# Gated cross-attention and mixture of experts: single transfers, a reordered opening, and a longer lag in chunk 0

### Which function is being tuned?

```python
x = x + tanh(g_xattn) * einsum('bsd,sod->bso', layernorm(x), ctx[itok])
n = layernorm(x)
probs = softmax(n @ router_W + router_b)           # top 3 of 15 kept: cw
shared = relu(n @ sW1 + sb1) @ sW2 + sb2
h = relu(einsum('nd,edh->neh', n, eW1) + eb1)
routed = einsum('ned,ne->nd', einsum('neh,ehd->ned', h, eW2) + eb2, cw)
x = x + tanh(g_ffn) * (shared + routed)
```

### What was edited?

One transfer replaces four for a chunk of x and for a chunk of output, and for each half of the last output. The context comes in five pieces (8, 8, 8, 4, 4 matrices) in place of four of 8, and the last bank is copied in two halves by ScalarE and VectorE. The transposes of the normalised x of chunk 0 and the product that brings x into the banks go ahead of the last two context banks. The epsilon of the first second norm is added on VectorE in place of GpSimd. The router of chunk 0 is cut in two, the statistics of chunk 1 too; two of GpSimd's weight splits, a low part and a weight split of VectorE, and a rounding of ScalarE move behind the gates of chunk 0. The fillers go from 30 to 24 and from 11 to 3. In chunk 0 the second products run six steps behind, and chunk 1 makes up for the one left over.

```diff
-    CTX_LOADS = 4
+    CTX_PIECES = [8, 8, 8, 4, 4]
+    CTX_GROUPS = [(n, j) for n, size in enumerate(CTX_PIECES) for j in range(0, size, TILES)]
+    CTX_COPIES_ACT, CTX_COPIES_DVE = 5, 4
...
-        def load_x(eng, c, qs=range(Q)):
-            for q in qs:
-                rows = x.rearrange("b (c q i) d -> c q b (i d)", q=Q, i=TILES)[c, q, :, :]
-                eng.dma_start(tiles_of(c)[32 * q:32 * q + 32, :], rows).then_inc(x_loaded[c], 16)
+        def load_x(eng, c):
+            rows = x.rearrange("b (c q i) d -> c q b (i d)", q=Q, i=TILES)[c, :, :, :]
+            eng.dma_start(tiles_of(c), rows).then_inc(x_loaded[c], 16)
+
+        def store_tiles(eng, c, i, n):
+            rows = out.rearrange("b (c q i) d -> c q b i d", q=Q, i=TILES)[c, :, :, i:i + n, :]
+            eng.dma_start(rows, out_sb[c % 2][:, i:i + n, :]).then_inc(out_stored[c % 2], 16)
...
-            load_x(sp, 0, (0, 1))
...
             def rsqrt_first(half):
-                pool.wait_ge(first_mean_var, half + 1)
-                pool.tensor_scalar(var_eps2[:, own], mean_var2[:, own, 1], EPS, None, ALU.add).then_inc(first_var_eps, 1)
...
             rsqrt1(1)
-            for n in range(2, 4):
-                lo_w1(n)
             pool.wait_ge(gates_done, 1)
-            for n in range(4, len(W1_LO_POOL)):
+            for n in range(2, len(W1_LO_POOL)):
                 lo_w1(n)
...
             def first_two():
+                router(0, range(0, 2))
                 pe.wait_ge(first_hi, 2)
...
-                router(0)
+                router(0, range(2, 4))
...
-            keep_awake(30, y_bank)
-            for m in range(CTX_BANKS):
+            keep_awake(24, y_bank)
+            for m in range(CTX_BANKS - 2):
                 transpose_ctx(m)
             transpose_xn(0)
             x_first()
+            for m in range(CTX_BANKS - 2, CTX_BANKS):
+                transpose_ctx(m)
...
-            keep_awake(11, y_bank)
+            keep_awake(3, y_bank)
...
-                    if u >= LAG:
+                    if c == 0:
+                        if u > LAG:
+                            second(0, u - LAG - 1)
+                    elif u >= LAG:
                         second(c, u - LAG)
-                    elif c > 0 and u < LAG:
+                    else:
+                        if c == 1 and u == 0:
+                            second(0, NE - LAG - 1)
                         second(c - 1, NE + u - LAG)
...
-            load_x(act, 0, (2, 3))
+            load_x(act, 0)
...
-            hi_t(0, 0)
             norm1(1, 0)
             norm1(1, 1)
             copy_gates(0)
             act.wait_ge(ctx_transposed, CTX_BANKS)
             copy_spread(0)
             copy_xnT(1)
+            hi_t(0, 0)
...
-            for q in range(Q):
-                rows = out[:, LAST * POS + TILES * q + 2:LAST * POS + TILES * q + 4, :]
-                act.dma_start(rows, out_sb[LAST % 2][32 * q:32 * q + 32, 2:4, :]).then_inc(out_stored[LAST % 2], 16)
+            store_tiles(act, LAST, 2, 2)
...
             def stats_first(half):
...
+                dve.wait_ge(first_mean_var, half + 1)
+                nc.vector.tensor_scalar(var_eps2[:, own], mean_var2[:, own, 1], EPS, None, ALU.add)\
+                  .then_inc(first_var_eps, 1)
...
-            copy_ctx(7)
+            copy_ctx(7, 2, 2)
...
             lo_first(0)
+            stats1(1, range(0, 2))
             lo_first(1)
-            stats1(1)
+            stats1(1, range(2, 4))
             means1(1)
...
             gates(0)
-            low(0, 0)
             copy_gates_first()
-            lo_w2(0)
...
+                    if c == 0 and u == 1:
+                        lo_w2(0)
+                    if c == 0 and u == 2:
+                        low(0, 0)
```

More of the change, by code:

```diff
@@ L69, in gated_moe_block @@
     PICK_ACT = 10
-    CTX_LOADS = 4
-    ROWS = NMAT * P // CTX_LOADS // P
+    CTX_PIECES = [8, 8, 8, 4, 4]
+    CTX_GROUPS = [(n, j) for n, size in enumerate(CTX_PIECES) for j in range(0, size, TILES)]
+    CTX_COPIES_ACT, CTX_COPIES_DVE = 5, 4
     BLOCK = 32
@@ L166, in gated_moe_block @@
         early = gates_all[:, :, :].rearrange("p e c -> p (e c)")
-        ctx_raw = early[:, 0:NMAT * P].rearrange("p (n j d) -> p n j d", n=CTX_LOADS, j=ROWS)
+        ctx_raw = early[:, 0:NMAT * P].rearrange("p (m d) -> p m d", m=NMAT)
         w1_raw = x_sb[:, NTILE - NE:NTILE, :]
@@ L184, in gated_moe_block @@
         w1_loaded, w2_loaded = [sem(f"w1_loaded{n}") for n in range(2)], [sem(f"w2_loaded{n}") for n in range(2)]
-        ctx_loaded = [sem(f"ctx_loaded{n}") for n in range(CTX_LOADS)]
+        ctx_loaded = [sem(f"ctx_loaded{n}") for n in range(len(CTX_PIECES))]
         x_loaded = [sem(f"x_loaded{n}") for n in range(NCHUNK)]
@@ L231, in gated_moe_block, with ctx_bank, ctx_tiles @@
         CTX_BANKS = NMAT // TILES
+        def ctx_bank(m, k):
+            return z[0] if m == CTX_BANKS - 1 and k >= 2 else z[m % Z_BANKS]
+        def ctx_tiles(m, k, tiles):
+            n, j = CTX_GROUPS[m]
+            size, a = CTX_PIECES[n], sum(CTX_PIECES[:n])
+            dst = ctxT[:, a:a + size, :].rearrange("d m o -> d (m o)").rearrange("d (p j) -> d p j", j=size)
+            src = ctx_bank(m, k)[:, :].rearrange("d (j p) -> d p j", j=TILES)
+            return dst[:, :, j + k:j + k + tiles], src[:, :, k:k + tiles]
         def gates_bank(c):
@@ L265, in gather @@
                 if c == 1:
-                    sp.wait_ge(ctx_copied_act, CTX_BANKS // 2)
-                    sp.wait_ge(ctx_copied_dve, CTX_BANKS // 2)
+                    sp.wait_ge(ctx_copied_act, CTX_COPIES_ACT)
+                    sp.wait_ge(ctx_copied_dve, CTX_COPIES_DVE)
                 for n in own:
@@ L291, in store @@
                 sp.wait_ge(out_ready, c + 1)
-                for q in range(Q):
[L293 to L296, removed]
-            load_x(sp, 0, (0, 1))
[L299 to L302, removed]
+                store_tiles(sp, c, 0, TILES)
+            for n, size in enumerate(CTX_PIECES):
+                m = sum(CTX_PIECES[:n])
+                rows = ctx_w.rearrange("m o d -> (m o) d")[m * P:(m + size) * P, :]
+                sp.dma_start(ctx_raw[:, m:m + size, :].rearrange("p j d -> p (j d)"),
+                             rows.rearrange("(p j) d -> p (j d)", j=size)).then_inc(ctx_loaded[n], 16)
             load_x(sp, 1)
@@ L346, in _ @@
             sp.wait_ge(out_ready, LAST + 1)
[L347 to L351, removed]
+            store_tiles(sp, LAST, 0, 2)
+            sp.wait_ge(out_stored[0], 16 * (NCHUNK // 2))
+            sp.wait_ge(out_stored[1], 16 * (NCHUNK // 2 + 1))
         @block.gpsimd
@@ L454, in transpose_ctx @@
             def transpose_ctx(m):
-                n, j = m * TILES // ROWS, m * TILES % ROWS
+                n, j = CTX_GROUPS[m]
                 pe.wait_ge(ctx_loaded[n], 16)
@@ L460, in transpose_ctx @@
                 for i in range(TILES):
-                    mm = nc.tensor.transpose(z[m % Z_BANKS][:, i * P:(i + 1) * P], ctx_raw[:, n, j + i, :],
+                    if m == CTX_BANKS - 1 and i == 2:
+                        pe.wait_ge(ctx_copied_act, 3)
+                    mm = nc.tensor.transpose(ctx_bank(m, i)[:, i * P:(i + 1) * P], ctx_raw[:, sum(CTX_PIECES[:n]) + j + i, :],
                                              ident[:, :])
@@ L479, in x_first @@
             def x_first():
-                pe.wait_ge(x_loaded[0], 16 * Q)
+                pe.wait_ge(x_loaded[0], 16)
                 for half in range(2):
@@ L535, in transpose_xn2, with router @@
                 mm.then_inc(xn2_transposed, 1)
-            def router(c):
+            def router(c, tiles=range(TILES)):
                 p = c % 2
                 if c == 0:
-                    pe.wait_ge(first_lo, 2)
+                    pe.wait_ge(first_lo, tiles[-1] // 2 + 1)
                     pe.wait_ge(first_added, 2)
@@ L550, in router @@
                     pe.wait_ge(out_ready, c - 2)
-                for i in range(TILES):
+                for i in tiles:
                     sl = slice(i * P, (i + 1) * P)
@@ L556, in router @@
                                           router_parts[:, 0, :], start=False, stop=True)
-                mm.then_inc(logits_done, 1)
+                if tiles[-1] == TILES - 1:
+                    mm.then_inc(logits_done, 1)
             def transpose_gates(c):
@@ L872, in hi_t, with copy_ctx @@
                 nc.scalar.activation(t_hi[n][:, :], t[n], ACT.Copy).then_inc(t_hi_made, 1)
-            def copy_ctx(m):
+            def copy_ctx(m, k=0, tiles=TILES):
                 act.wait_ge(ctx_transposed, m + 1)
[L877 to L881, removed]
+                dst, src = ctx_tiles(m, k, tiles)
+                nc.scalar.activation(dst, src, ACT.Copy).then_inc(ctx_copied_act, 1)
             def hi_w1(a, b):
@@ L897, in _ @@
             copy_ctx(0)
+            copy_ctx(2)
+            copy_ctx(4)
             act.wait_ge(scales_loaded, 32)
```

(40 more changed lines are left out.)

### Where does the old version spend its time?

One profiled execution on the slowest core, in us unless ns is written; L12 is line 12 of the kernel. 1 busy time (PEld: TensorE's weight loads), 2 busy tenths in 40 slices (PEclk: granted clock), 3 DMA queues, 4 the chain that ended last, 5 costly groups with the idle time before them and its releaser, 6 DMA issues.

```text
span 246.4 us, 4840 instructions
## 1 busy us (share of the span) xinstructions
PE 234.1 (95%) x1362; PEld 188.2 (76%) x1362; DVE 186.7 (76%) x526; ACT 138.2 (56%) x265; POOL 163.2 (66%) x181
## 2 busy tenths in 40 slices
PE   7689899889999999999999999999999999999992
PEld 7557688568878887788778887888878878877881
DVE  3588997967799588977898689966897698745551
ACT  2276756646845883468427762579346645554431
POOL 2226786848995866496848966597459764897740
PEclk9999999999999999999999999999999999999997
DMA  5893398438873599479416962395018801880101
GB/s 192 289 309 104 99 351 273 127 97 294 301 244 99 179 373 307 113 241 405 130 49 172 405 217 58 92 375 223 3 48 281 354 7 49 274 364 3 43 1 43
DMA packets 30540, 46.73 MB, mean 190 GB/s; under 512 B 4377, under 2 KB 23098, under 8 KB 28466
## 3 DMA queue, kind: packets, MB, share of 16 engines
q1 hardware_dynamic: 29936, 46.17, 55.8%
q10 hardware_dynamic: 578, 0.26, 0.5%
HBM read 36.73 MB, written 2.34 MB: 159 GB/s over the span
## 4 chain that ended last, share of the span: by engine, by line
PE 86%; DVE 6%; DMA 4%; issue 1%; SPq 1%; ACT 1%; POOL 0%; DVEq 0%; ACTq 0%
PE z L595 12%; PE y_bank L625 12%; PE y_bank L626 12%; PE y_bank L624 12%; PE z L597 11%; PE z L596 11%; DMA gates_all<-in_ctx 4%; PE att_bank L514 2%; PE att_bank L571 2%; PE att_bank L676 1%; PE flip_bank L534 1%; PE small_bank L656 1%; PE flip_bank L476 1%; PE small_bank L555 1%; PE small_bank L553 1%
## 5 line engine op out<-in xcount | busy, mean ns | idle before, releaser
L424 POOL TENSOR_TENSOR t_lo<-t_all,t_hi 128x512 fp32r<-128x512 f32 x98 | 128.1, 1319 | 48.6 <-ACT t_hi L872 47.9
L872 ACT ACTIVATE t_hi<-t_all 128x512 fp32r<-128x512 f32 x128 | 78.8, 626 | 73.7 <-DVE t_all L1151 72.4
L1151 DVE SCALAR_TENSOR_TENSOR t_all<-z,neg_b1T,gates_all 128x512 f32<-128x512 f32 x120 | 87.7, 743 | 24.6 <-PE z L597 17.1
L595 PE MATMUL z<-x_hi,w_hi 128*128 128x512 f32 x126 | 53.1, 421 | 0.0
L625 PE MATMUL y_bank<-t_hi,w_lo 128*128 128x512 f32 x128 | 50.6, 395 | 0.0
L626 PE MATMUL y_bank<-t_lo,w_hi 128*128 128x512 f32 x128 | 50.5, 394 | 0.0
L624 PE MATMUL y_bank<-t_hi,w_hi 128*128 128x512 f32 x128 | 50.4, 394 | 0.0
L597 PE MATMUL z<-x_hi,w_lo 128*128 128x512 f32 x126 | 49.8, 395 | 0.0
L596 PE MATMUL z<-x_lo,w_hi 128*128 128x512 f32 x126 | 49.5, 393 | 0.0
L1160 DVE TENSOR_TENSOR t_lo<-t_all,t_hi 128x512 fp32r<-128x512 f32 x30 | 25.2, 842 | 9.2 <-ACT t_hi L872 6.5
L625 PEld LDWEIGHTS y_bank<-t_hi,w_lo 128*128 128x128 f32 x128 | 24.1, 188 | 5.8
(11 more groups left out here) (155 smaller groups left out, 271.4 us busy)
## 6 DMA issues: line engine op xcount, KB each, us to landing
gates_all<-gates_scratch SPq DMA_DIRECT2D x16, 1024.0 KB, 7.2
ctx_of_pos<-ctxT SPq DMA_DIRECT2D x112, 64.0 KB, 2.4
gates_all<-gates_scratch SPq DMA_DIRECT2D x14, 512.0 KB, 5.1
gates_all<-gates_scratch SPq DMA_DIRECT2D x8, 768.0 KB, 8.9
gates_all<-in_ctx SPq DMA_DIRECT2D x4, 512.0 KB, 7.0
x_sb<-in_x SPq DMA_DIRECT2D x30, 64.0 KB, 2.0
out_dram<-out_sb SPq DMA_DIRECT2D x28, 64.0 KB, 1.7
x_sb<-in_L_ffn_eW SPq DMA_DIRECT2D x1, 512.0 KB, 5.0
```

The source lines that it names most:

```text
L424: pool.tensor_tensor(t_lo[n][:, :], t[n], t_hi[n][:, :].bitcast(F32), ALU.subtract).then_inc(t_lo_made_pool, 1)
L595: nc.tensor.matmul(zu, w1_hi[:, u, :], x2_hi[p][:, :], start=True, stop=False)
L872: nc.scalar.activation(t_hi[n][:, :], t[n], ACT.Copy).then_inc(t_hi_made, 1)
L1151: nc.vector.scalar_tensor_tensor(t[n], z[u % Z_BANKS][:, :], neg_b1T[:, u:u + 1], gates_all[:, u - 1, :], ALU.max, ALU.mult).then_inc(t_re ...
```

### How long did it take before?

| what | value |
|---|---|
| median of three runs | 249.95 us |
| the profiled execution: time, span | 248.19 us, 246.4 us |
| granted TensorE clock, mean | 0.995 |
| TensorE busy | 234.1 us (95%) |
| VectorE busy | 186.7 us (76%) |
| ScalarE busy | 138.2 us (56%) |
| GpSimd busy | 163.2 us (66%) |
| 70 to 242 us: TensorE busy of 172 us | 171.46 us |
| 35 to 40 us: VectorE busy of 5 us | 5.00 us |

### Did it help?

Run time went up by 4.6%.

The change made the kernel slower: 262.12 us, the median of four runs (259.98 to 264.24), against 250.07 us before. The ratio is 1.0463, with a 95% interval of 1.0386 to 1.054. The prediction was 248.0 us.

What follows compares the result with a forecast made beforehand. TensorE was taken to bound the kernel from 70 to 242 us, unchanged. Opening and chunk 0 leave 0.5 us, the end 1.2: 1.7, with fewer waits 1.9, so 249.95 to 248.0 us, range 246.0 to 249.7.

Steps and rivals of the forecast that it cites:

- saving of issue time: End: one store for four on ScalarE saves three issues of about 0.40 us each, 1.2 us.
- its worst case: Full VectorE delays chunk 1's norm and gates 2 us more, single transfers as slow as four: 251 us; slower given 0.05.
- 2.0 us early: Opening: context, statistics, GpSimd split and epsilon changes together bring chunk 0's gates to TensorE about 2.0 us earlier.
- The context's 0.5 us: Opening: smaller last pieces, earlier issue and a split last copy bring the context about 0.5 us forward, less for transposes.
- the 1.5 forecast: Opening: statistics moved out 0.4 us, GpSimd's split moved some 0.9 us, epsilon on VectorE 0.2 us.
- The part on GpSimd: Opening: without GpSimd's weight split beside it, VectorE's gate product falls from 0.67 towards 0.19 us; some 0.9 over two.
- What chunk 0 gives back: Chunk 0's loop: VectorE gets a 0.96 us weight split and 0.69 us low part; chunk 1's cross result only 0.9 earlier.
- The wait ahead of chunk 1's gates: TensorE's 2.09 us idle before 50.27 us stays, behind a router chain the change doesn't shorten.
- The lag of six costs what was forecast, 0.7 us,: After chunk 1's gates: one second product more to do, three matmuls at 0.23 us, leaving 0.5 of 1.2 us gained.

### Why was the prediction wrong?

**The main cause: x of chunk 0 comes 8 us later, because its single transfer gets only some 4 of the 16 DMA engines and stands in the queues beside the context.** The step that failed is the price of the single transfers. The prediction took them as a saving of issue time, 1.2 us at the end, and nothing else; its worst case had "the single transfers take as long as four did", and it never asked whether one would take longer. The wait for x was not in its sum at all. The transfer has its four groups of 32 rows as its outermost dimension. After the change, with nothing else under way, such loads of later chunks of x moved 100 GB/s with 26% of the 16 engines busy, and the two last stores, with the same outermost dimension, together 97 GB/s with 27%. With x in two transfers of half the size (outermost dimension 2) it was 51 GB/s and 13%, and the kernel took 279.77 us. With x in four transfers, 32 rows outermost, x came at 8.68 us in place of 13.20, and the kernel took 255.49 us in place of 262.12. In the kernel before, loading x by single transfers, chunk 0's on ScalarE's queue, was alone enough: 257.51 us against 248.84.

The Trainium skill states this rule on its page "DMA: Bandwidth & Descriptors", in the section "Why a DMA increments its semaphore by 16 and not by 1": a transfer is split over the largest number of engines, up to 16, that divides the slowest dimension (other than 1) of both its sides. By that rule it is 4 here, 2 for the halves and 16 for 32 rows (an estimate from the page), and the traces agree: 27% and 13% of 16 engines, and bursts of up to 0.9 for 32 rows.

**The place in the queues is the second half.** With four transfers all issued by ScalarE, while SyncE issued the context from 0.72 us on, x came at 8.7 us. With two of the four on SyncE's queue ahead of the context it came at 5.29 us, and the kernel took 251.98 us against 249.6. So with x and the output loaded and stored as before, 4.6% of extra time shrinks to 1.1%. The earlier issue of the context was counted as a gain; it was paid for by x. What was not run is a single transfer ahead of the context, so how the two halves add up is known only in this order. The Trainium skill says on the same page, "DMA: Bandwidth & Descriptors", in the section "Issuing engines are not separate DMA queues", that what different engines issue runs on the same 16 DMA engines and interleaves; the trace agrees, as the two last stores, on two queues, shared 27% of the engines (14.1% and 13.3%).

**How a late x becomes 12 us.** VectorE sits 10.23 us at x's statistics, and the copies of the context banks stand behind them; TensorE waits 4.54 us for a bank, and its granted clock falls to 0.50. The gates of chunk 0 come 7.5 us late (33.70 against 26.21). The prediction had them 2.0 us early. With x in four transfers they came at 29.13 us, and with two of the four ahead of the context at 26.07, so the whole delay is x's. The spans of the two profiled executions, 246.4 and 260.2 us, divide like this:

| stretch, us | before | after | more |
|---|---|---|---|
| start to the gates of chunk 0 | 26.21 | 33.70 | 7.5 |
| from there to the gates of chunk 1 | 24.06 | 26.26 | 2.2 |
| from there to the end of VectorE's last work | 192.67 | 195.37 | 2.7 |
| from there to the end | 3.46 | 4.87 | 1.4 |

The third stretch is 193.37 us with x and the output in four transfers, so 2.0 of its 2.7 us go with the single transfers too. Of these, 1.66 us is a wait before chunk 3's cross product at 81.91 us, which is gone with x in four transfers. That the slow loads held up the transfers behind them is my reading; it was not tried alone. The rest, 2.2 us in chunk 0 and 0.7 us, is the reordering and the lag, below.

**The end was forecast 1.2 us shorter and became 1.4 us longer.** The forecast was that one store in place of four saves three issues of 0.40 us. On ScalarE issuing went from 1.78 to 1.09 us:

```profile
242.97 1.78 ACTq L971 DMA_DIRECT2D out_dram<-out_sb  x4
255.36 1.09 ACTq L271 DMA_DIRECT2D out_dram<-out_sb  x1
```

That saves 0.7 us, not 1.2. And the sum left out the moving: from the end of the issue to the end of the span it is 3.75 us with single stores (260.2 - 256.45) and was 1.65 us with four (246.4 - 244.75), so 2.1 us longer.

**The opening by itself was oversized.** With x early, the gates came at 26.07 us (25.51 in another run), not 24.2. The context's 0.5 us turned into a loss: the last two banks stand behind the normalised x, so the cross product began at 15.76 us (15.19 in the other run), before at 14.73. From there to the gates it is 10.31 us in place of 11.48, so 1.17 us gained of the 1.5 forecast. The part on GpSimd was right: without the weight split beside it, VectorE's two products took 0.19 and 0.22 us, in place of 0.67 and 0.65.

**What chunk 0 gives back was undersized.** The prediction had chunk 1's cross result 0.9 us earlier where the gates were 2.0 us earlier, so 1.1 us lost behind the gates, with the weight split and the low part moved into the loop of chunk 0 at their old 0.96 and 0.69 us. They took 1.27 and 1.64 us in their new place, and the add of chunk 1's cross product began 6.91 us behind the gates, not 4.71. Where they had stood, VectorE now waits 0.74 and 0.85 us for TensorE: they had filled waits, and the copy of the spread gates begins only 0.2 us sooner behind the gates (2.23 us, before 2.41). This loss of 2.2 us shows again at the gates of chunk 1, 26.24 us behind those of chunk 0, before 24.06. It is read from the traces; the two pieces were not put back alone. The wait ahead of chunk 1's gates stayed, as forecast (2.44 us, before 2.09).

**The lag of six costs what was forecast, 0.7 us,** and nothing came back for it. From chunk 1's gates to the last VectorE work it is 193.37 us with the lag of six (x and the output in four transfers), before 192.67 us. With chunk 0 at five steps again the kernel took 251.19 us, with six 251.98; the intervals of the two overlap, so this is likely and not settled.

Added up, with x placed as before and x and the output in four transfers: the gates 0.1 us earlier, chunk 0's loop 2.2 us longer, one second product 0.7 us, so about 2.8 us more; measured 251.98 - 249.6 = 2.4 us. The profiled execution of that kernel had 4.6 us more (251.0 against 246.4): in it the clock fell to 0.56 in chunk 0, whose stretch became 28.13 us, 1.9 us more than the 26.24 and 26.26 of the profiles in which it kept its clock there.

### What carries over to other kernels?

Before merging small transfers into one, look at the outermost dimension of the merged pattern: here 4 in place of 32 took most of the DMA engines away. Compare the DMA share and the GB/s of the new transfer with the old, not just the number of issues. What a long program of VectorE or ScalarE waits for first should be first in the queues, ahead of bulk that is wanted later. And work moved off one critical stretch has to be priced where it lands, beside whatever the other engines do there, and by what it hid behind where it came from.

### What did the runs show of the hardware that was not expected?

The rate of the transfers went by their outermost dimension in proportion: 51 GB/s with 2 and 97 GB/s with 4, each time for two queues together. A second queue added nothing: with 4, one queue alone moved 100 GB/s. Issuing, too, was held up: SyncE's one issue of `router_bias` took 5.67 us after the change, 1.01 us before, and 0.43 us with x and the output in four transfers. The executions of one kernel differ in the clock they were granted: the kernel with x in four transfers took 253.24 us at a mean clock of 0.996 and 255.5 us at 0.982, so a dry TensorE seems to cost a part of its time that isn't the same in each run.
